# Attention and FFN on one core: loop over batches written out, first group listed apart, maxima 11 tiles ahead

## What was changed

The loop becomes straight code for all batches. Group 0 gets its own list of scratch uses and maxima. Its maxima are computed from the high parts of q and k alone (64 rows), read where they were rounded, without the DMA copy and without the remainders; the two first maximum rows are turned in a bank of the value products. One turn of group 0 goes into the other such bank. The dequantised FFN weights are finished at slot 12 of group 0 instead of in the prologue, and the FFN of batch 0 runs in groups 1 to 3 instead of 0 to 2. In all later slots the maxima are made 11 tiles ahead, and the turned maxima go to slots 5 and 13 (from 0 and 9). The sum of the two streams moves from slot 15 of group 2 to slot 6 of a later group. Some loads share other buffers.

```diff
-STEP_0 = {0: ("proj", 0), 1: ("proj", 1), 2: ("proj", 2), 3: ("turn_1", 0), 4: ("turn_1", 1), 5: ("maxrow", 1),
-          6: ("xn_turn", 1), 7: ("turn_1", 2), 8: ("ffn1", 0), 9: ("proj", 3), 10: ("maxrow", 0), 11: ("turn", 0),
-          12: ("turn", 1), 13: ("ffn_turn", 0), 14: ("turn", 2), 15: ("ffn2", 0)}
...
-SCRATCH = {0: ("maxrow", 1), 1: ("ffn1", 0), 2: ("turn", 0), 3: ("turn", 1), 4: ("proj", 0), 5: ("proj", 1),
-           6: ("proj", 2), 7: ("proj", 3), 8: ("ffn_turn", 0), 9: ("maxrow", 0), 10: ("out_turn", 0),
-           11: ("out_turn", 1), 12: ("turn", 2), 13: ("out", 0), 14: ("ffn2", 0), 15: ("final", 0)}
+SCRATCH = {1: ("ffn1", 0), 2: ("turn", 0), 3: ("turn", 1), 4: ("proj", 0), 5: ("maxrow", 1), 6: ("proj", 1),
+           7: ("proj", 2), 8: ("proj", 3), 9: ("ffn_turn", 0), 10: ("out_turn", 0), 11: ("out_turn", 1),
+           12: ("turn", 2), 13: ("maxrow", 0), 14: ("out", 0), 15: ("ffn2", 0)}
+MAX_AHEAD = 11
+
+
+
+GROUP_0 = {0: [("proj", 2, 1)], 1: [("proj", 2, 2)], 2: [("proj", 2, 3)], 3: [("proj", 3, 0)], 4: [("proj", 3, 1)],
+           5: [("proj", 3, 2)], 6: [("maxrow", 0, 1), ("turn", 1, 0)], 7: [("proj", 3, 3), ("turn", 1, 1)],
+           8: [("turn", 1, 2)], 9: [("xn_turn", 1)], 10: [("lora", 0)], 11: [("lora", 1)], 13: [("turn", 2, 0)],
+           14: [("turn", 2, 1), ("maxrow", 1, 0)], 15: [("turn", 2, 2)]}
+GROUP_0_MAX = {0: [(0, 6), (0, 7)], 2: [(0, 8), (0, 9)], 3: [(0, 10), (0, 11)], 4: [(0, 12), (0, 13)],
+               5: [(0, 14), (0, 15)], 8: [(1, 0), (1, 1)], 9: [(1, 2)], 10: [(1, 3), (1, 4)], 11: [(1, 5)],
+               12: [(1, 6)], 13: [(1, 7)], 14: [(1, 8), (1, 9)], 15: [(1, 10)]}
...
+def block_of(b, g):
+
+    f = g - 1 if b == 0 else g
+    return f if 0 <= f < FB else None
+
+
+def scratch_use(b, g, s):
+
+    if s == 0:
+        if b == 0 and g >= 2:
+            return "xn_turn", g
+        return ("final", b - 1) if b > 0 and g == 1 else None
+    kind, arg = SCRATCH[s]
+    last = b == B - 1
+    absent = {
+        "ffn1": block_of(b, g) is None, "ffn_turn": block_of(b, g) is None, "ffn2": block_of(b, g) is None,
+        "turn": last and g >= 2, "proj": last and g >= 1, "maxrow": last and g == 3 and arg == 0,
+    }.get(kind, False)
+    return None if absent else (kind, arg)
...
-        def batches(eng, body):
-
-            body("first", 0)
-            with eng.Fori(1, B - 1) as b:
-                body("mid", b)
-            body("last", B - 1)
+        def batches(body):
+
+            for b in range(B):
+                for g in range(1 if b == 0 else 0, GROUPS):
+                    body(b, g)
...
+            def copy_hi(m, pair):
+
+                sp.wait_ge(hi_ready, HI_0[pair] if m == 0 else m * 6 + 2 * pair + 4)
+                if m:
+                    sp.wait_ge(hi_copied[pair], 16 * m)
+                sp.dma_start(q_split[m % GROUPS][0:64, 2 * pair:2 * pair + 2, :].bitcast(F32),
+                             q_hi[m % GROUPS][0:64, 2 * pair:2 * pair + 2, :].bitcast(F32)).then_inc(hi_copied[pair], 16)
...
+            def first_max_tile(s):
+
+                head, rows = s // NT, slice((s % NT) * P, (s % NT + 1) * P)
+                if s % NT == 0:
+                    pe.wait_ge(hi_ready, (2, 3, 5, 6)[head])
+                wait(pe, max_done, s - 1)
+                nc.tensor.matmul(max_ps[s % 2][:], q_hi[0][0:64, head, rows], k_hi[0][0:64, :], start=True,
+                                 stop=True).then_inc(max_full, 1)
+
+            def first_max_row(head):
+
+                pe.wait_ge(max_done, NT * (head + 1))
+                wait(pe, first_row_read, head)
+                nc.tensor.transpose(pv_ps[0][0:NT, 0:P], neg_max[0][:, NT * head:NT * (head + 1)],
+                                    ident[:]).then_inc(first_row_full, 1)
...
+            for j in (1, 0):
+                turn_heads(early["turn", 0, j], 0, 0, j)
+            for t in range(NT):
+                last = nc.tensor.transpose(pv_ps[1][:, t * P:(t + 1) * P], rotated[0][:, t, P:2 * P], ident[:])
+            last.then_inc(early_turn_full, 1)
+            keep_busy(2, score_ps[0][:])
+            for s in range(NT):
+                first_max_tile(s)
+            first_max_row(0)
+            first_max_tile(4)
+            first_max_tile(5)
+            keep_busy(3, score_ps[1][:])
...
+            for s in range(SLOTS):
+                score_tile(0, 0, s)
+                for use in GROUP_0.get(s, []):
+                    if use[0] == "proj":
+                        pe.wait_ge(w_lo_ready, use[1] + 1)
+                        project(early[use], use[1], use[2])
+                    elif use[0] == "turn":
+                        turn_heads(early[use], use[1], use[1] % 2, use[2])
+                    elif use[0] == "maxrow":
+                        max_row_turn(early[use], use[1], use[1], use[2])
+                    elif use[0] == "xn_turn":
+                        pe.wait_ge(xn_tok_ready, 2)
+                        turn4(early[use], lambda t: x_tok[1][:, t, :])
+                    elif use[0] == "lora":
+                        lora(use[1])
+                for m, tile in GROUP_0_MAX.get(s, []):
+                    if m == 0:
+                        first_max_tile(tile)
+                    else:
+                        max_tile(m, tile)
+                if s == 1:
+                    first_max_row(1)
+                if s >= NT:
+                    pv_tile(s // NT - 1, 0, s // NT - 1, s % NT)
...
+                    ahead = n * SLOTS + s + MAX_AHEAD
+                    if ahead < B * GROUPS * SLOTS:
+                        max_tile(ahead // SLOTS, ahead % SLOTS)
...
+            for s in range(NT):
+                reduce_max(0, s)
+            split(early["turn", 0, 1], 0, 0, 1)
+            split(early["turn", 0, 0], 0, 0, 0)
+            for s in range(NT, 8):
+                reduce_max(0, s)
+            dve.wait_ge(hi_ready, 6)
+            for k in range(2):
+                last = nc.vector.tensor_tensor(q_split[0][64:128, 2 + k, :], pv_ps[1][64 * k:64 * k + 64, :],
+                                               q_hi[0][0:64, 2 + k, :].bitcast(F32), ALU.subtract)
+            last.then_inc(early_turn_read, 1)
...
+                    if s == 6 and ((b > 0 and g == 3) or (b == 1 and g == 0)):
+
+                        joined, last_g = (b, 2) if g == 3 else (0, 3)
+                        read(dve, scratch_at(joined, last_g, 14))
+                        read(dve, scratch_at(joined, last_g, 15))
+                        nc.vector.tensor_tensor(y_t[:], y_t[:], h[FB], ALU.add).then_inc(streams_joined, 1)
```

More of the change, by code:

```diff
@@ L260, in attention_ffn @@
[L260 to L277, removed]
+        o_tok1 = o_tok[1][:].rearrange("p a b -> p (a b)")
+        q_int = o_tok1[:, 0:2 * FB * D].bitcast(I32)
+        deq_w = o_tok1[:, 0:2 * FB * D]
+        h01 = h_all[:, 0:2, :].rearrange("p a b -> p (a b)")
+        scale_rep = h01[:, 0:2 * FB * D]
@@ new lines, in attention_ffn @@
+        la = [y_tok[0:R, :, :], h01[0:R, 2 * FB * D:8 * D].rearrange("r (i d) -> r i d", d=D)]
+        lb = w_ffn[0:R, :, :]
+        EARLY = [("xn_turn", 0)] + [("proj", g, t) for g in range(2) for t in range(NT)]
+        EARLY += [("proj", 2, 0), ("turn", 0, 1), ("turn", 0, 0)]
+        EARLY += [use for s in range(SLOTS) for use in GROUP_0.get(s, [])]
+        early = {use: Use(n) for n, use in enumerate(EARLY)}
+        later = {}
+        for b in range(B):
+            for g in range(GROUPS):
+                for s in range(SLOTS):
+                    use = scratch_use(b, g, s) if b or g else None
+                    if use:
+                        later[b, g, s] = use + (Use(len(EARLY) + len(later)),)
@@ L279, in full, with use_at, scratch_at @@
+        epi = [Use(len(EARLY) + len(later) + n) for n in range(4)]
+        def use_at(b, g, s):
+            return later.get((b, g, s), (None, None, None))
+        def scratch_at(b, g, s):
+            return later[b, g, s][2]
         def full(eng, u):
@@ L355, in body @@
[L355 to L384, removed]
@@ L391, in _ @@
+            copy_hi(0, 0)
+            copy_hi(0, 1)
+            place_first(0, max_first[:])
+            place_first(1, max_row[0][0:NT, :])
             load_x(2)
             load_x(3)
-            batches(sp, body)
+            place_max(early["maxrow", 0, 1], 0, 1)
+            copy_hi(1, 0)
+            copy_hi(1, 1)
+            read(sp, early["lora", 1])
+            load(w_o, wo, w_o_in)
+            place_max(early["maxrow", 1, 0], 1, 0)
+            copy_hi(2, 0)
+            copy_hi(2, 1)
@@ new lines, in body @@
+            def body(b, g):
+                n = b * GROUPS + g
+                if g == 1 and b > 0:
+                    read(sp, scratch_at(b, 1, 0))
+                    sp.dma_start(out[b - 1].rearrange("(t p) d -> p t d", p=P), out_tok[:]).then_inc(out_stored, 16)
+                if n + 2 < B * GROUPS:
+                    copy_hi(n + 2, 0)
```

(159 more changed lines are left out.)

508 lines of the change are left out of this document (176 added, 332 removed).

## The program it belongs to

```
xn   = layernorm(x)                         # x: 4 batches x 512 rows x 128, fp32
q, k = rope(rms_norm(xn @ Wq)), rope(rms_norm(xn @ Wk))   # 16 query heads, 4 key/value heads of 64
p    = softmax(q @ k.T)                     # per head, 512 x 512
attn = (p @ v) @ Wo
h    = xn                                   # FFN: three blocks
for blk in range(3):
    y = h @ w[2*blk] + bias                 # w = dequantised weights + lora_b @ lora_a
    y = gelu(layernorm(y) * gamma + beta)
    h = h + y @ w[2*blk+1] + bias
out  = x + attn + h
```

## Where the time went without the edit

| | before |
|---|---|
| time, median of 3 | 600.69 us (598.74 to 605.38) |
| profiled execution | 603.2 us, span 601.4 us |
| TensorE busy | 564.7 us, 94% of the span |
| VectorE, ScalarE, GpSimd busy | 388.9, 320.5, 284.0 us |
| mean granted TensorE clock | 0.966 of 2.4 GHz |
| TensorE busy from 0 to 20, 20 to 40, 40 to 60 us | 9.94, 12.88, 13.11 us |
| TensorE busy from 120 to 200 us | 79.51 us |
| one maximum reduced on VectorE (128x512) | 687 ns mean, 256 of them |
| share of TensorE in the chain that ended last | 85% |

### Profiler output for the unedited kernel

The page is one execution under the profiler, slowest core; times in us unless marked ns, Lnnn a source line. Parts: engine busy times, 40 slices in busy tenths (PEclk is TensorE's granted clock), DMA queues, the critical chain, the costliest instruction groups (busy, mean ns, idle before and its releaser), DMA issues.

```text
span 601.4 us, 10377 instructions
## 1 busy us (share of the span) xinstructions
PE 564.7 (94%) x3679; PEld 498.5 (83%) x3679; DVE 388.9 (65%) x777; ACT 320.5 (53%) x623; POOL 284.0 (47%) x171
## 2 busy tenths in 40 slices
PE   3667989999999999999999999999999999999996
PEld 2445879899899989899798998989798998889894
DVE  6874678667666667676556667666757766665322
ACT  3545475857554655657244574646454564636341
POOL 4887191927447380927319084563809183000000
PEclk9888889999999999999789899999999999999997
DMA  8030010000001000100001000010001000010000
GB/s 196 18 87 19 19 35 19 20 19 2 19 18 37 19 19 19 37 19 1 18 19 39 20 13 6 19 36 19 19 19 36 19 19 16 4 36 1 19 1 17
DMA packets 11155, 15.31 MB, mean 25 GB/s; under 512 B 1408, under 2 KB 8352, under 8 KB 11104
## 3 DMA queue, kind: packets, MB, share of 16 engines
q1 hardware_dynamic: 11104, 14.63, 10.8%
HBM read 5.05 MB, written 1.05 MB: 10 GB/s over the span
## 4 chain that ended last, share of the span: by engine, by line
PE 85%; DVE 8%; ACT 3%; issue 2%; DMA 1%; POOL 0%; DVEq 0%; POOLq 0%
PE pv_ps L699 34%; PE score_ps L689 11%; PE max_ps L671 10%; PE score_ps L690 9%; PE scratch_ps L646 7%; DVE neg_max L894 2%; PE scratch_ps L812 2%; PE scratch_ps L652 2%; PE scratch_ps L654 2%; PE scratch_ps L653 2%; PE scratch_ps L823 2%; PE scratch_ps L720 1%; PE scratch_ps L722 1%; PE scratch_ps L721 1%; DMA q_split<-q_hi 1%
## 5 line engine op out<-in xcount | busy, mean ns | idle before, releaser
L699 PEld LDWEIGHTS pv_ps<-v_one,probs 128*128 128x128 f32 x2048 | 271.1, 194 | 15.7 <-issue 3.1
L524 ACT ACTIVATE probs<-score_ps 128x512 f32<-128x512 f32 x256 | 152.6, 596 | 225.5 <-PE score_ps L690 224.7
L699 PE MATMUL pv_ps<-v_one,probs 128*128 128x65 f32 x2048 | 259.7, 271 | 0.0
L894 DVE TENSOR_REDUCE neg_max<-max_ps 128x1 f32<-128x512 f32 x256 | 173.3, 687 | 72.6 <-PE max_ps L671 69.6
L689 PE MATMUL score_ps<-q_split,k_hi 128*128 128x512 f32 x256 | 124.2, 485 | 1.5 <-issue 1.5
L671 PE MATMUL max_ps<-k_hi,q_split 128*128 128x512 f32 x256 | 118.2, 469 | 6.8 <-DMA q_split<-q_hi 5.0
L690 PE MATMUL score_ps<-q_hi,k_lo 65*128 65x512 f32 x256 | 102.8, 401 | 0.0
L438 POOL TENSOR_TENSOR rotated<-raw 128x1280 f32<-128x1280 f32 x12 | 27.8, 2320 | 119.0 <-ACT v_one L494 119.0
L671 PEld LDWEIGHTS max_ps<-k_hi,q_split 128*128 128x128 f32 x256 | 49.8, 196 | 21.1 <-DVE neg_max L894 6.7
L888 DVE TENSOR_TENSOR q_split<-scratch_ps,q_hi 64x512 fp32r<-64x512 f32 x64 | 44.1, 690 | 23.0 <-ACT q_hi L508 22.4
L446 POOL TENSOR_TENSOR rms_rs<-sum_eps,minus_half 128x20 f32<-128x20 f32 x15 | 53.1, 3542 | 1.2
(11 more groups left out here) (110 smaller groups left out, 648.5 us busy)
## 6 DMA issues: line engine op xcount, KB each, us to landing
q_split<-q_hi SPq DMA_DIRECT2D x32, 256.0 KB, 3.0
out_tok<-x SPq DMA_DIRECT2D x5, 256.0 KB, 3.1
out<-out_tok SPq DMA_DIRECT2D x4, 256.0 KB, 3.4
xn_t<-w_proj SPq DMA_DIRECT2D x1, 576.0 KB, 7.7
h<-x SPq DMA_DIRECT2D x2, 256.0 KB, 4.6
o_tok<-wo SPq DMA_DIRECT2D x1, 512.0 KB, 3.5
q_hi<-max_row SPq DMA_DIRECT2D x31, 4.0 KB
probs<-qweights SPq DMA_DIRECT2D x1, 384.0 KB, 6.2
```

The source lines that it names most:

```text
L524: nc.scalar.activation(probs[s // NT % 2][:, s % NT, :], score_ps[s % 2][:], ACT.Exp).then_inc(exp_done, 1)
L699: last = nc.tensor.matmul(pv_ps[hd % 2][:, c * 65:(c + 1) * 65], probs[hd % 2][:, kc, c * P:(c + 1) * P], v_one[slot][:, kc, :], start=(kc ...
L894: nc.vector.tensor_reduce(neg_max[slot][:, s:s + 1], max_ps[s % 2][:], AX.X, ALU.max, negate=True).then_inc(max_done, 1)
```

## Measured

Change in run time: +23.2%.

The changed kernel takes 741.26 us (median, 737.91 to 748.32) against 600.95 us before: ratio 1.2317, 95% interval 1.2204 to 1.2429. It is 23% slower, where 586 us had been forecast.

A forecast was written before the change was run, and what follows sets the result against it. TensorE was taken to bound the kernel, busy nearly throughout from 100 to 575 us. 601 less 14 (group 0), plus 4 (moved matmuls), less 5 (stalls) gave 586 us, with 574 to 597 in 8 of 10 cases.

The forecast's parts named there:

- the loop and the join: Loop written out and join moved from slot 15: spares two stalls around 290 and 328 us, about 5 us together.
- Group 0 sooner: Group 0, from first score matmul to group 1's: 40 to 44 us instead of 51, group 1 starting 12 to 16 us sooner.
- the copy of the high parts: Group 0: first maxima use high parts alone, so the first copy leaves the chain before the first score, about 5 us earlier.
- two stalls: Around 290 and 328 us, each followed by slow clock; sparing both was to gain about 5 us together.
- The moved matmuls: FFN block and five of group 1's maxima, moved into later, full groups: cost 3 to 4 us again there.
- the rival: Last maximum reduced one slot before its turn: VectorE 687 ns late in 15 groups, clock drops, 10 to 20 us back, 602 us.
- slower: Whole kernel: the case of a time slower by over 1%, given a chance of 0.05.

## Looking back

### Why the prediction was wrong

The forecast was 586 us, from two gains (14 us in group 0, 5 us from the loop and the join) and one small cost (4 us); measured were 741 us. The main cause: in 28 of 31 places TensorE waits for VectorE at the matmul that turns a half's maxima into a row, 64.5 us in all, and behind 24 of these waits it runs at half clock for microseconds, so that nearly the same matmuls keep it busy 93 us longer. With VectorE's reduction moved to the front of its slot and its sum of squares one slot earlier, and nothing else changed, the kernel took 587.1 us.

- **Group 0 sooner, right in size, in part for another reason.** Group 1 was forecast to start 12 to 16 us earlier. With the later slots put back as they were, it starts at 76.5 us; with straight code alone at 89.7 us, 13.2 us later. In the changed kernel's own profile it is 84.2 us, as group 0 ran at half clock for some 20 us. About 5 us of the gain were to come before the first score, from the copy of the high parts that no longer stands there; the first score came 6.7 us earlier. But of the 5.0 us of waits from which this was read, TensorE spent only 1.2 us before the first score; the other 3.8 us end at 59.4 us, at group 1's maxima, and 2.5 us of such a wait remain. What else brought the first score forward was not separated.
- **The loop and the join, right in size, in part by luck.** About 5 us were to come from sparing two stalls, near 290 and 328 us, by writing out the loop and moving the sum of the two streams away from slot 15. Writing out the loop of the kernel before, and nothing else, gave a ratio of 0.9876, 7 us. The stall at 328 us (1.50 us) went with the loop. The one near 290 us is a wait of 0.99 us at a turned row, where that sum (2.14 us) stood ahead of VectorE's reduction; it stayed, at 0.92 us, and only the half clock behind it was not there. The kernel before thus already showed once, in small, what the change then did in nearly every group.
- **The moved matmuls, about right as far as measured.** 3 to 4 us were set against the gains. With the old slots and the new group 0 the profiled span is 580.9 us, against 592.1 us with straight code alone: 11.2 of the 13.2 us gained at the start are kept, so 2.0 us were paid back. In that kernel only the FFN block moves to later groups; the five maxima of group 1 stay in group 0, and their price was not measured alone.
- **The step that failed: the price and the chance of the rival.** The prediction named the right mechanism, a half's last maximum reduced one slot before it is turned, took VectorE to be late by one reduction (687 ns) once in each of 15 groups, came with the clock to 10 to 20 us, or 602 us, and gave "slower" 5%. Both factors were too small, and the time came out 155 us above the forecast. There are two such places in a group, and TensorE waits 2.3 us in them on average: 64.5 us of waits, where 15 times 687 ns are 10.3 us. The prediction looked at what VectorE does in that one slot, not at the queue that it brings along. In slot 12 that queue goes back to slot 10, where the split of the output stood 3.83 us for ScalarE. Nor does one slot between reduction and turn cost a wait by itself: in the kernel before, the half that was turned in slot 0 also had its last maximum reduced only one slot earlier, and TensorE waited there in three places, 2.5 us in all.
- **VectorE works in order.** Its share of busy time is 52%, so it has room; but a reduction whose tile was there at 211.64 us began at 215.68 us, behind seven operations of slots 10 to 12. Putting the reduction first in each slot, with the maxima still 11 ahead, took the waits from 64.5 to 10.5 us and the time to 606.1 us, a ratio of 0.9999 to the kernel before. The Trainium skill (TensorE: Matmul & The Clock Gate, the table at its head) calls VectorE's queue a strict FIFO; the trace agrees.
- **The clock more than doubled the price.** The prediction let the clock fall behind a wait, but with 10 to 20 us for everything. TensorE was busy 93 us longer than before for nearly the same matmuls, at a mean clock of 0.845, and idle 52 us longer. With eight needless matmuls in each of the 31 places, so that TensorE does not stand still, the clock was 0.986 and the time 662.4 us: 79 us less, with work added. The Trainium skill (TensorE: Matmul & The Clock Gate, section "HAM oscillation — how this bites in real kernels") tells of a kernel whose clock falls again at each wait of its loop. This trace agrees for 24 of the 28 waits, though the waits of that kernel are about 3 to 5 us and 11 of those here only about 2.0 us.
- **A second cost, not seen at all.** With the maxima 13 ahead the waits were gone (0.7 us), yet the kernel was no faster than before (ratio 1.0063), since groups with an FFN block took 35.7 us instead of 33.6 us. The change also moves the sum of squares (1.48 us) from slot 10 to slot 11; in the new order VectorE stands idle in slot 10 for ScalarE, 3.83 us, and the sum comes behind that wait. Moving it back took those groups to 34.2 us and the time to 585.7 us.
- **Gelu beside the output turn, partly shown.** The change puts Gelu, with two table loads of 1.28 us, into the slot just ahead of the output turn. Moved one slot earlier, with 13 ahead, the time fell from 605.7 to 597.8 us, while another wait came up on GpSimd. The Trainium skill (ScalarE: Activation LUTs, section "What ACT_TABLE_LOAD costs") gives the same length for one load, 1283 ns; the further time for a drain that it counts does not show as a gap here, where the activation starts 0.02 us after the load ends.

How much of the loss at 11 ahead is Gelu's place alone was not tried.

### What to carry to other kernels

When a producer is moved nearer to its consumer, count what stands ahead of it in the in-order queue of the engine between, back to the last place where that engine itself waits; its busy share says nothing of that. In this kernel 64.5 us of waits, mostly 2 to 3.4 us long, cost at least 79 us more in half clock behind them, so price both, and price every place in the group. Put the operation that another engine waits for first in its slot, and leave long work that nobody waits for where the engine would stand idle anyway.

### What the runs showed of the hardware that was not expected

Twelve profiles show the new group 0, with small differences in what it makes for group 1. In nine of them it took 41.7 to 47.2 us, in three 53.1 to 53.7 us. Two kernels with the very same group 0 lie at the two ends: 41.7 us with the maxima 11 ahead and the reductions first, 53.1 us in the changed kernel. In both, TensorE waits 2.47 us for the copied high parts of group 1, until 53.5 and 54.8 us. Windows after that wait, of the kernel with the reductions first:

```profile
55.00:60.00 5.00, 5.00 (x27) 4.24 (x27) 4.97 (x5) 2.95 (x4) 4.92 (x3) 0.71 0.23 46
60.00:65.00 5.00, 5.00 (x33) 4.13 (x33) 4.15 (x8) 0.72 (x2) 3.88 (x4) 1.00 0.01 3
```

And of the changed kernel:

```profile
55.00:60.00 5.00, 5.00 (x20) 4.42 (x20) 4.88 (x5) 1.25 (x3) 4.92 (x3) 0.50 0.26 52
60.00:65.00 5.00, 5.00 (x19) 4.03 (x19) 1.37 (x2) 1.70 (x2) 3.65 (x2) 0.50 0.00 0
...
70.00:75.00 5.00, 5.00 (x20) 4.61 (x21) 2.74 (x6) 0.60 (x1) 4.92 (x3) 0.50 0.17 40
75.00:80.00 5.00, 5.00 (x25) 4.41 (x24) 1.39 (x2) 2.66 (x5) 4.71 (x2) 0.63 0.16 65
```

In the second the clock stays at half for about 20 us, with TensorE busy all that time; in the first it is back within some 5 us. That makes most of the 11 us of difference between executions that run the same code up to there. Several of the times above spread over 10 us, and this may be why; only one execution of each kernel was traced, so it is not shown. What decides how long the clock stays low is open.

The other surprise is the lower end. Waits of about 1 us at a turned row went both ways: in the kernel before, two of 0.99 us were followed by a clock of 0.50 in one case (295 to 300 us) and of 1.00 in the other (435 to 440 us). 14 waits of up to 1.0 us left the mean clock at 0.978, while 28 waits of 2.3 us on average brought it to 0.845.
